# Layer 2's field interactions in a DLRM tower: how its doubled input xk is made on TensorE, and where that step stands

## The chip, the cores and the metric

The kernel runs on one core of one Trainium2 chip. The metric is the device time of one execution in microseconds (us), taken as the median of several runs. TensorE (PE) does matrix products, VectorE (DVE) and GpSimd (POOL) work elementwise, ScalarE (ACT) converts and applies ReLU, SyncE (SP) issues transfers. Each engine takes its own instructions strictly in the order in which they are written, and waits on semaphores that the others raise. Loading a stationary operand into TensorE (PEld) is listed as an engine of its own, since it overlaps the matmuls.

## The reference: what is computed

Thirty-nine embedding tables are looked up for 2048 samples, 16 numbers each. Three layers of a compressed interaction network follow, and then a small dense tower. What matters here is the three layers:

```python
x0 = inputs; xk = inputs            # [samples, 39, 16]
for idx, (W, b) in enumerate([(w0, b0), (w1, b1), (w2, b2)]):
    z = jnp.einsum('bhd,bkd,hks->bsd', x0, xk, W) + b[None, :, None]
    z = jax.nn.relu(z)
    if idx != 2:
        half = z.shape[1] // 2      # 64 of 128
        xk = z[:, :half, :]         # goes into the next layer
        direct.append(z[:, half:, :])
    else:
        direct.append(z)
logit = jnp.sum(jnp.concatenate(direct, axis=1), axis=-1)
h = jnp.concatenate([logit, dense_ctx], axis=1)
y = relu(relu(h @ W_top1 + b_top1) @ W_top2 + b_top2) @ W_top3
```

So a layer multiplies every field of x0 with every row of xk, and contracts the products with a weight matrix. Layer 1 needs layer 0's result, and layer 2 needs layer 1's.

## The kernel before

**Tiles and stages.** The samples go in 16 blocks of 128, and each block in 4 tiles (`q` = 0 to 3) of 4 of the 16 embedding dimensions, so a tile has 512 columns and there are 64 tiles. In a tile, VectorE makes products of 128 partitions by 512 columns, two such chunks in one instruction ("a group", 1,024 columns), and TensorE contracts them into one PSUM bank. Layers 1 and 2 have 20 chunks, in 10 groups, and layer 0 has 7 chunks in 4 groups.

**Three kinds of group** (the table `KINDS`). A group `N` is multiplied in full float32, which TensorE does as two recorded matmuls per chunk. A group `G` or `V` is split: ScalarE rounds the products to float32r (`product_hi`, `high_part`, L581), and GpSimd (`G`, L444) or VectorE (`V`, L748) makes what was rounded off (`product_lo`). TensorE then does three single-pass matmuls per chunk: hi times the weights' high part (L905), hi times the weights' low part (L907), and lo times the high part (L868). The kinds are `GVNN` for layer 0, `NGVGNGVGNN` for layer 1 and `NGVGNGVGNG` for layer 2. TensorE does a group's low passes one group late: behind the high passes of the next group.

**The order of a tile** is written out by hand in `work` of each engine. TensorE contracts layer 1 of this tile, then layer 0 of the next tile, then layer 2 of this tile. VectorE multiplies in the same order. Layer 0 of the next tile stands between layers 1 and 2 so that TensorE has work while layer 1's result is turned into layer 2's input. Small steps stand beside them, on fixed tiles of a block: on TensorE `dense_3` and `turn` around layer 1's end for `q` = 1 and 2, `dense_1` in front of layer 2 for `q` = 0, and `turn` in front of it for `q` = 1.

**xk.** A product needs xk's 64 rows on 128 partitions, each row twice. ScalarE applies bias and ReLU to the first 64 partitions of the PSUM bank (`feed`), and a matmul with a constant matrix of zeros and ones writes the doubled xk into a PSUM bank (`feed_twice`). For layer 1 it is a single float32r pass (L857): ScalarE writes a rounded copy (`xk_parts[0:64]`, L589) and a full copy (`xk[1][0:64]`, L592), VectorE subtracts the one from the other into `xk_parts[64:128]` (`xk_low_part`, L755), and the matmul adds the two halves as it doubles them. VectorE does that low part ahead of group 6 of layer 2. For layer 2 it is one float32 matmul (L860, two records) of `xk_once`, which ScalarE writes once (L592). It stands on TensorE behind group 0 of layer 0 (the arguments `0, 2, tile` of `contract`), and VectorE's first product of layer 2 waits for it.

**Between layer 0 and layer 2 on VectorE** stand `sum_2` (L788, for `q` = 0, 2, 3), on `q` = 0 also `logits` (L797, twice), and for `q` = 1, 2, 3 `sum_10` (L783). `sum_10` waits for ScalarE's `direct_1` (L604), which reads the other 64 partitions of layer 1's bank right behind `feed`.

**GpSimd** does its low parts in order, with the gathers of the next blocks' embeddings (L436) in between.

Of the kernel before, what the change touches and what calls it, by code (L numbers as in the profile page):

```python
# [26 lines left out]
HALF = 64  # L27
SIZE = 128
P = 128
# [174 lines left out]
def build(nc, t):  # L204
# [5 lines left out]
    with ExitStack() as ctx:  # L210
# [66 lines left out]
        xk = [None, ps("xk1", [P, COLS]), ps("xk2", [P, COLS])]  # L277
        xk_once = sb("xk_once", [P, COLS])
        twice = sb("twice", [P, P])
        xk_parts = sb("xk_parts", [P, COLS], fp32r)  # L280
# [45 lines left out]
        xk_once_ready = [None, sem("xk1_once_ready"), sem("xk2_once_ready")]  # L326
        xk1_parts_ready = sem("xk1_parts_ready")
        xk_ready = [None, sem("xk1_ready"), sem("xk2_ready")]
# [13 lines left out]
        def _(sp):  # L342
            sp.dma_start(ids_all[:], t["ids"].rearrange("(i p) f -> p i f", p=P)).then_inc(ids_loaded, 16)
            sp.dma_start(ident[:], t["ident"]).then_inc(ident_loaded, 16)
            sp.dma_start(twice[:], t["twice"]).then_inc(twice_loaded, 16)
            sp.dma_start(logit_10[:], t["twice_parts"]).then_inc(twice_loaded, 16)
# [75 lines left out]
        def _(pool):  # L422
# [24 lines left out]

            nc.gpsimd.memset(xk_once[0:HALF, :], 0.0)
            nc.gpsimd.memset(wt1_ctx[:, :], 0.0)
# [45 lines left out]
        def _(act):  # L495
# [88 lines left out]
            def feed(layer, q, contracted):  # L584


                act.wait_ge(product_used, contracted)
                if layer == 0:
                    nc.scalar.activation(xk_parts[0:HALF, :], z_of(q)[0:HALF, :], ACT.Relu,  # L589
                                         bias=bias[layer][0:HALF, :])  # L590
                to = xk[1][0:HALF, :] if layer == 0 else xk_once[HALF:P, :]
                nc.scalar.activation(to, z_of(q)[0:HALF, :], ACT.Relu,  # L592
                                     bias=bias[layer][0:HALF, :]).then_inc(xk_once_ready[layer + 1], 1)
# [112 lines left out]
        def _(dve):  # L706
            dve.wait_ge(cin_w_loaded, 16 * (2 * BANDS + 2 + 2 * (2 * PIECES + 1)))
            nc.vector.tensor_add(w0_sum, w0_sum, w0_swapped).then_inc(w0_summed, 1)
            dve.wait_ge(twice_loaded, 16 * 2)
            nc.vector.tensor_copy(twice_parts[:], logit_10[:])  # L710
# [41 lines left out]
            def xk_low_part(layer, tile):  # L752

                dve.wait_ge(xk_once_ready[layer], tile + 1)
                nc.vector.tensor_tensor(xk_parts[HALF:P, :], xk[layer][0:HALF, :],  # L755
                                        xk_parts[0:HALF, :].bitcast(fp32), ALU.subtract)\
                    .then_inc(xk1_parts_ready, 1)

# [46 lines left out]
            def work(i, first=False, last=False):  # L805
                for q in range(TILES):
# [15 lines left out]
                    if q > 0:  # L822
                        sum_10(i, q)
                    dve.wait_ge(xk_ready[2], tile + 1)
                    make(i, second_layer, None, tile + 1 if next_zeroth else None)
# [9 lines left out]
        def _(pe):  # L835
# [17 lines left out]
            def feed_twice(layer, tile):  # L853

                if layer == 1:
                    pe.wait_ge(xk1_parts_ready, tile + 1)
                    last = nc.tensor.matmul(xk[1][:, :], twice_parts[:, :], xk_parts[:, :], start=True, stop=True)  # L857
                else:
                    pe.wait_ge(xk_once_ready[2], tile + 1)
                    last = nc.tensor.matmul(xk[2][:, :], twice[:, :], xk_once[:, :], start=True, stop=True)  # L860
                last.then_inc(xk_ready[layer], 1)

# [84 lines left out]
            pe.wait_ge(w_twin_loaded, 16 * 2)  # L947
            pe.wait_ge(twice_loaded, 16 * 2)
            pe.wait_ge(zeroed, 1)
# [3 lines left out]
            def work(i, first=False, last=False):  # L953
                for q in range(TILES):
# [7 lines left out]
                    if next_zeroth:  # L962
                        contract(i, next_zeroth, tile + 1, q + 1, 0, 2, tile)
                    else:
                        feed_twice(2, tile)
# [55 lines left out]
```

## Time and profile before

| | us |
|---|---|
| median of 3 runs | 2508.75 (2505.78 to 2508.99) |
| the profiled execution, its own time | 2502.06 |
| its span, from first to last instruction | 2500.2 |
| mean granted TensorE clock | 0.998 |

| engine | busy us | share of the span |
|---|---|---|
| TensorE | 2412.0 | 96% |
| TensorE, weight loads | 1593.4 | 64% |
| VectorE | 2282.4 | 91% |
| ScalarE | 1321.8 | 53% |
| GpSimd | 2137.7 | 85% |

The chain of work that ended last runs over TensorE for 93% of the span. A matmul's record is longer than its distance to the next one, since matmuls are pipelined: their cost is read from the distance of two starts.

### The profile page before, as it was taken

Reading aid. Unit: us, or ns where it says so; the run is one execution under the profiler, and the core shown is the slowest. Engines: PE = TensorE matmul, PEld = TensorE weight load, DVE = VectorE, ACT = ScalarE, POOL = GpSimd, SP = SyncE. Lnnn points to the kernel's source line nnn. Section 1 sums busy time; section 2 is a strip of 40 time slices with the busy share of each in tenths; the row PEclk is TensorE's granted clock in tenths of the full one; section 3 lists DMA queues with packets and bytes.
Section 4 is the critical chain, followed back from the end, with each engine's and each line's share of the span. In section 5 each row is a group of like instructions: output and inputs, shape, how many; then the busy total and the mean of one; then the engine's idle time right before and its main releaser. Section 6 shows DMA issues by size and latency. Waiting matters only on the chain.

```text
span 2500.2 us, 31925 instructions
## 1 busy us (share of the span) xinstructions
PE 2412.0 (96%) x8832; PEld 1593.4 (64%) x8832; DVE 2282.4 (91%) x2074; ACT 1321.8 (53%) x1568; POOL 2137.7 (85%) x1303
## 2 busy tenths in 40 slices
PE   0799999999999999999999999999999999999998
PEld 0466666666666666666666666666666666666665
DVE  1699899898989989899898989989899898989986
ACT  1355555555555555555555555555555555555543
POOL 6899899898989989899898989989899898987654
PEclk9999999999999999999999999999999999999999
DMA  3745655554645636655555645635555555645631
GB/s 96 250 154 217 221 184 184 207 202 182 235 152 204 231 136 220 220 180 188 205 203 183 235 152 204 231 134 221 217 184 187 208 199 184 235 149 205 229 127 73
DMA packets 119943, 476.77 MB, mean 191 GB/s; under 512 B 22997, under 2 KB 55398, under 8 KB 79659
## 3 DMA queue, kind: packets, MB, share of 16 engines
q1 hardware_dynamic: 90784, 466.64, 50.3%
q0 software_dynamic: 19968, 5.15, 2.0%
q10 hardware_dynamic: 9163, 4.64, 0.7%
q8 instruction: 13, 0.21, 0.0%
q14 instruction: 15, 0.12, 0.0%
HBM read 468.55 MB, written 7.74 MB: 190 GB/s over the span
## 4 chain that ended last, share of the span: by engine, by line
PE 93%; POOL 4%; issue 1%; DVE 1%; DMA 1%; ACT 0%; POOLq 0%; DVEq 0%
PE z_bank L892 36%; PE z_bank L905 17%; PE z_bank L868 17%; PE z_bank L907 16%; POOL gathered_x L436 3%; PE xk L860 2%; PE side L924 2%; PE side L932 1%; POOL product_lo L444 1%; PE side L850 1%; PE xk L857 1%; DVE products L741 1%; DMA x_bcast<-x0t_scratch 0%; PE side L939 0%; DMA ids_all<-in_ids 0%
## 5 line engine op out<-in xcount | busy, mean ns | idle before, releaser
L444 POOL TENSOR_TENSOR product_lo<-products,product_hi 128x1024 fp32r<-128x1024 f32 (+1 forms) x640 | 1523.5, 2396 | 197.1 <-ACT product_hi L581 184.0
L741 DVE TENSOR_TENSOR products<-xk,x_bcast 128x1024 f32<-128x1024 f32 x1024 | 1210.2, 1216 | 15.5 <-PE xk L860 7.6
L581 ACT CAST product_hi<-products 128x1024 fp32r<-128x1024 f32 (+1 forms) x640 | 672.1, 1050 | 762.0 <-DVE products L741 742.2
L892 PE MATMUL z_bank<-products,w_whole 128*128 128x512 f32 (+1 forms) x2176 | 1026.7, 594 | 3.0 <-DVE products L741 3.0
L905 PE MATMUL z_bank<-product_hi,w_hi 128*128 128x512 f32 (+1 forms) x1920 | 826.9, 442 | 18.1 <-ACT product_hi L581 18.1
L436 POOL DMA_INDIRECT gathered_x<-in_tbl,ids_now x624 | 608.2, 975 | 143.6 <-issue 127.8
L868 PE MATMUL z_bank<-product_lo,w_hi 128*128 128x512 f32 (+1 forms) x1920 | 726.1, 459 | 0.3
L907 PE MATMUL z_bank<-product_hi,w_lo 128*128 128x512 f32 (+1 forms) x1792 | 702.9, 392 | 0.0
L892 PEld LDWEIGHTS z_bank<-products,w_whole 128*128 128x128 f32 (+1 forms) x2176 | 407.4, 189 | 309.9 <-issue 263.8
L868 PEld LDWEIGHTS z_bank<-product_lo,w_hi 128*128 128x128 f32 (+1 forms) x1920 | 360.7, 189 | 208.8 <-issue 152.6
L905 PEld LDWEIGHTS z_bank<-product_hi,w_hi 128*128 128x128 f32 (+1 forms) x1920 | 361.7, 188 | 147.2 <-issue 65.3
L907 PEld LDWEIGHTS z_bank<-product_hi,w_lo 128*128 128x128 f32 (+1 forms) x1792 | 337.8, 188 | 119.6 <-issue 53.9
L748 DVE TENSOR_TENSOR product_lo<-split_products,product_hi 128x1024 fp32r<-128x1024 f32 (+1 forms) x320 | 389.0, 1216 | 0.0
L581 ACT CAST product_hi<-split_products 128x1024 fp32r<-128x1024 f32 (+1 forms) x320 | 324.6, 1014 | 62.9 <-DVE split_products L741 41.7
L741 DVE TENSOR_TENSOR split_products<-xk,x_bcast 128x1024 f32<-128x1024 f32 x256 | 312.7, 1221 | 0.3
L741 DVE TENSOR_TENSOR products<-x_stack_now,x_pair 117x1024 f32<-117x1024 f32 (+1 forms) x192 | 193.9, 1038 | 29.8 <-ACT x_stack_now L573 29.8
L592 ACT ACTIVATE xk_once<-z_bank,bias 64x512 f32<-64x512 f32 x64 | 43.7, 683 | 231.8 <-PE z_bank L892 231.8
L783 DVE TENSOR_TENSOR block_sum<-direct 128x512 f32<-128x512 f32 x16 | 11.1, 693 | 93.8 <-ACT direct L604 93.8
L788 DVE TENSOR_TENSOR block_sum<-block_sum,direct 128x512 f32<-128x512 f32 x48 | 91.0, 1896 | 5.1 <-ACT direct L615 5.1
L741 DVE TENSOR_TENSOR split_products<-x_stack_now,x_pair 117x1024 f32<-117x1024 f32 x64 | 78.3, 1224 | 0.0
L850 PE MATMUL side<-ident,gathered_x 128*128 128x128 f32 (+1 forms) x128 | 20.6, 286 | 56.6 <-DMA gathered_x<-in_tbl,ids_now 56.6
L860 PE MATMUL xk<-xk_once,twice 128*128 128x512 f32 x128 | 69.0, 620 | 0.8 <-ACT xk_once L592 0.8
(41 smaller groups left out, 698.3 us busy)
## 6 DMA issues: line engine op xcount, KB each, us to landing
x_bcast<-x0t_scratch SPq DMA_DIRECT2D x256, 1024.0 KB, 5.7
x_pair<-x0t_scratch SPq DMA_DIRECT2D x64, 1638.0 KB
x_bcast<-x0t_scratch SPq DMA_DIRECT2D x64, 768.0 KB, 4.8
x_bcast<-x0t_scratch SPq DMA_DIRECT2D x64, 256.0 KB, 4.7
x_stack<-x0t_scratch SPq DMA_DIRECT2D x64, 234.0 KB
gathered_x<-in_tbl,ids_now POOLq DMA_INDIRECT x624, 3.5
x0t_scratch<-x0t SPq DMA_DIRECT2D x16, 256.0 KB
x0t_scratch<-x0t SPq DMA_DIRECT2D x16, 160.0 KB
```

Of the source, the lines that this page charges most:

```text
L436: pool.indirect_dma_start(gathered_x[:, f * DIM:(f + 1) * DIM], None, tables[f][:, :], bass.IndirectOffsetOnAxis(ids_now[:, f:f + 1], 0))\
L444: nc.gpsimd.tensor_tensor(product_lo[0:r, at, 0:group.n, :], product_of(i, group, group.c, group.n), product_hi[0:r, at, 0:group.n, :].bit ...
L581: nc.scalar.copy(product_hi[0:r, at, 0:group.n, :], product_of(i, group, group.c, group.n))\
L741: last = nc.vector.tensor_tensor(product_of(i, group, c, n), a.unsqueeze(1).broadcast_to([r, n, COLS]), b, ALU.mult)
L748: nc.vector.tensor_tensor(product_lo[0:r, at, 0:group.n, :], product_of(i, group, group.c, group.n), product_hi[0:r, at, 0:group.n, :].bit ...
L788: nc.vector.tensor_add(block_sum_2[:, :], block_sum_2[:, :], direct_2[:, :]).then_inc(summed_2, 1)
L860: last = nc.tensor.matmul(xk[2][:, :], twice[:, :], xk_once[:, :], start=True, stop=True)
L868: last = nc.tensor.matmul(z_now, w_hi[0:r, at, :], product_lo[0:r, part_slot(i, group), c - group.c, :], start=False, stop=(ends and c == ...
L892: last = nc.tensor.matmul(z_now, w_whole[0:r, place[which, c], :], product_of(i, group, c, 1)[:, 0, :], start=(c == 0), stop=(ends and lat ...
L905: nc.tensor.matmul(z_now, w_hi[0:r, at, :], hi, start=(c == 0), stop=False)
L907: nc.tensor.matmul(z_now, w_lo[0:r, at, :], hi, start=False, stop=False)
L924: last = nc.tensor.matmul(side[:, m * P:(m + 1) * P], w[:, m * P:(m + 1) * P], x, start=(n == 0), stop=(n == len(parts) - 1))
```

## The change

Layer 2's xk is now made as layer 1's is. ScalarE writes a rounded copy and a full copy (two activations where there was one), VectorE makes the low part in front of its first product of layer 2, and TensorE adds the two by one float32r pass. That pass stands behind group 1 of layer 0 instead of group 0. The buffers `xk_once` and `twice`, their load and their clearing are gone.

```diff
-        xk_once = sb("xk_once", [P, COLS])
-        twice = sb("twice", [P, P])
...
-        xk1_parts_ready = sem("xk1_parts_ready")
+        xk_parts_ready = [None, sem("xk1_parts_ready"), sem("xk2_parts_ready")]
...
-            sp.dma_start(twice[:], t["twice"]).then_inc(twice_loaded, 16)
...
-            nc.gpsimd.memset(xk_once[0:HALF, :], 0.0)
...
                 act.wait_ge(product_used, contracted)
-                if layer == 0:
-                    nc.scalar.activation(xk_parts[0:HALF, :], z_of(q)[0:HALF, :], ACT.Relu,
-                                         bias=bias[layer][0:HALF, :])
-                to = xk[1][0:HALF, :] if layer == 0 else xk_once[HALF:P, :]
-                nc.scalar.activation(to, z_of(q)[0:HALF, :], ACT.Relu,
+                nc.scalar.activation(xk_parts[0:HALF, :], z_of(q)[0:HALF, :], ACT.Relu, bias=bias[layer][0:HALF, :])
+                nc.scalar.activation(xk[layer + 1][0:HALF, :], z_of(q)[0:HALF, :], ACT.Relu,
                                      bias=bias[layer][0:HALF, :]).then_inc(xk_once_ready[layer + 1], 1)
...
-                    .then_inc(xk1_parts_ready, 1)
+                    .then_inc(xk_parts_ready[layer], 1)
...
                     if q > 0:
                         sum_10(i, q)
+                    xk_low_part(2, tile)
                     dve.wait_ge(xk_ready[2], tile + 1)
...
-                if layer == 1:
-                    pe.wait_ge(xk1_parts_ready, tile + 1)
-                    last = nc.tensor.matmul(xk[1][:, :], twice_parts[:, :], xk_parts[:, :], start=True, stop=True)
-                else:
-                    pe.wait_ge(xk_once_ready[2], tile + 1)
-                    last = nc.tensor.matmul(xk[2][:, :], twice[:, :], xk_once[:, :], start=True, stop=True)
-                last.then_inc(xk_ready[layer], 1)
+                pe.wait_ge(xk_parts_ready[layer], tile + 1)
+                nc.tensor.matmul(xk[layer][:, :], twice_parts[:, :], xk_parts[:, :], start=True, stop=True)\
+                    .then_inc(xk_ready[layer], 1)
...
                     if next_zeroth:
-                        contract(i, next_zeroth, tile + 1, q + 1, 0, 2, tile)
+                        contract(i, next_zeroth, tile + 1, q + 1, 1, 2, tile)
```

**TensorE, layer 0 of the next tile in a tile of block 0.** Before, from group 0's high passes on (L905 and L907 are passes over `product_hi`, L868 over `product_lo`, L892 full float32, L860 the doubling of layer 2's xk):

```order
L905 MATMUL z_bank<-product_hi,w_hi 128x512
L907 MATMUL z_bank<-product_hi,w_lo 128x512
L905 MATMUL z_bank<-product_hi,w_hi 128x512
L907 MATMUL z_bank<-product_hi,w_lo 128x512
L860 MATMUL xk<-xk_once,twice 128x512
L905 MATMUL z_bank<-product_hi,w_hi 128x512
L907 MATMUL z_bank<-product_hi,w_lo 128x512
L905 MATMUL z_bank<-product_hi,w_hi 128x512
L907 MATMUL z_bank<-product_hi,w_lo 128x512
L868 MATMUL z_bank<-product_lo,w_hi 128x512 x2
L892 MATMUL z_bank<-products,w_whole 128x512 x2
```

The same place in the changed kernel, whose lines stand some ten lower (L895, L897, L858 and L882 are the four kinds of pass, L850 is the doubling):

```order
L895 MATMUL z_bank<-product_hi,w_hi 128x512
L897 MATMUL z_bank<-product_hi,w_lo 128x512
L895 MATMUL z_bank<-product_hi,w_hi 128x512
L897 MATMUL z_bank<-product_hi,w_lo 128x512
L895 MATMUL z_bank<-product_hi,w_hi 128x512
L897 MATMUL z_bank<-product_hi,w_lo 128x512
L895 MATMUL z_bank<-product_hi,w_hi 128x512
L897 MATMUL z_bank<-product_hi,w_lo 128x512
L858 MATMUL z_bank<-product_lo,w_hi 128x512 x2
L850 MATMUL xk<-xk_parts,twice_parts 128x512
L882 MATMUL z_bank<-products,w_whole 128x512 x2
```

The doubling has moved behind six more matmuls: group 1's four high passes and group 0's two low passes.

**VectorE, from the end of layer 0 to the first products of layer 2, on a tile with `q` = 1.** Before (L748 is a low part, L783 `sum_10`, L741 products):

```order
L748 TENSOR_TENSOR product_lo<-split_products,product_hi 117x1024 [waits hi_ready]
L783 TENSOR_TENSOR block_sum<-direct 128x512 [waits z1_evac,z0_evac]
L741 TENSOR_TENSOR products<-xk,x_bcast 128x1024 [waits product_used,xk2_ready]
L741 TENSOR_TENSOR products<-xk,x_bcast 128x1024 [waits lo_ready_pool]
```

In the changed kernel (here L741 is the low part of a group, L776 `sum_10`, L748 `xk_low_part` and L734 the products):

```order
L741 TENSOR_TENSOR product_lo<-split_products,product_hi 117x1024 [waits hi_ready]
L776 TENSOR_TENSOR block_sum<-direct 128x512 [waits z1_evac,z0_evac]
L748 TENSOR_TENSOR xk_parts<-xk,xk_parts 64x512 [waits xk2_once_ready]
L734 TENSOR_TENSOR products<-xk,x_bcast 128x1024 [waits product_used,xk2_ready]
L734 TENSOR_TENSOR products<-xk,x_bcast 128x1024 [waits lo_ready_pool]
```

The new low part stands behind `sum_10`, and the doubling on TensorE now waits for it.

**ScalarE at the end of layer 1.** Before:

```order
L592 ACTIVATE xk_once<-z_bank,bias 64x512 [waits product_used]
L604 ACTIVATE direct<-z_bank,bias 64x512
```

In the changed kernel:

```order
L584 ACTIVATE xk_parts<-z_bank,bias 64x512 [waits product_used]
L585 ACTIVATE xk<-z_bank,bias 64x512
L597 ACTIVATE direct<-z_bank,bias 64x512
```

`direct_1` (before L604, now L597), for which `sum_10` waits, has one more activation in front of it.

## Rows read from the trace of the kernel before

**Rows 1.** The page: busy time and share of the span, by engine.
```profile
PE 2412.0 (96%) x8832; PEld 1593.4 (64%) x8832; DVE 2282.4 (91%) x2074; ACT 1321.8 (53%) x1568; POOL 2137.7 (85%) x1303
```

**Rows 2.** The waits: waiting instruction, releaser, total us, times, longest.
```profile
DVE block_sum L783 <- ACT direct L604: 110.2, 43, 6.5
PE z_bank L892 <- DVE products L741: 3.0, 2, 1.6
```

**Rows 3.** Instruction groups by shape: busy us, mean ns, idle before.
```profile
L860 PE MATMUL xk<-xk_once,twice 128*128 128x512 f32 x128 | 69.0, 620 | 0.8 <-ACT xk_once L592 0.8
L857 PE MATMUL xk<-xk_parts,twice_parts 128*128 128x512 f32 x64 | 25.4, 397 | 2.1 <-DVE xk_parts L755 2.0
```

**Rows 4.** Timeline (start us, duration us, engine, line), q = 3, layer 1's end.
```profile
1417.03 0.68 ACT L604 ACTIVATE direct<-z_bank,bias 64x512 f32<-64x512 f32 x1
...
1417.82 0.69 DVE L783 TENSOR_TENSOR block_sum<-block_sum,direct 128x512 f32<-128x512 f32 x1 [0.18 <-ACT direct L604]
1418.43 2.35 DVE L741 TENSOR_TENSOR products<-xk,x_bcast 128x1024 f32<-128x1024 f32 x2
...
1417.06 1.12 PE L860 MATMUL xk<-xk_once,twice 128*128 128x512 f32 x2
...
1418.94 0.61 PE L868 MATMUL z_bank<-product_lo,w_hi 117*128 117x512 f32 x2
...
1421.58 1.88 PE L892 MATMUL z_bank<-products,w_whole 117*128 117x512 f32 x4
```

**Rows 5.** Timeline, ScalarE at a layer 0's end, with two activations for xk.
```profile
1273.96 0.68 ACT L589 ACTIVATE xk_parts<-z_bank,bias 64x512 fp32r<-64x512 f32 x1
...
1275.20 0.69 ACT L599 ACTIVATE direct<-z_bank,bias 64x512 f32<-64x512 f32 x1
```

**Rows 6.** Timeline at the start, the first xk: low part, doubling, product.
```profile
86.48 0.69 DVE L755 TENSOR_TENSOR xk_parts<-xk,xk_parts 64x512 fp32r<-64x512 f32 x1 [6.86 <-ACT xk L592]
...
87.21 0.19 PEld L857 LDWEIGHTS xk<-xk_parts,twice_parts 128*128 128x128 f32 x1 [2.86 <-DVE xk_parts L755]
...
87.75 1.22 DVE L741 TENSOR_TENSOR products<-xk,x_bcast 128x1024 f32<-128x1024 f32 x1 [0.59 <-PE xk L857]
```

**Rows 7.** Timeline, q = 3, layer 2's end: the last low part and its reader.
```profile
1434.24 2.40 POOL L444 TENSOR_TENSOR product_lo<-products,product_hi 128x1024 fp32r<-128x1024 f32 x1
...
1436.70 0.30 PEld L868 LDWEIGHTS z_bank<-product_lo,w_hi 128*128 128x128 f32 x2 [0.20 <-POOL product_lo L444]
```

**Rows 8.** Timeline, q = 0, layer 1's end and layer 2's start.
```profile
1303.02 2.02 DVE L797 TENSOR_REDUCE logit<-block_sum 128x128 f32<-128x512 f32 x2
1304.97 1.21 DVE L741 TENSOR_TENSOR products<-xk,x_bcast 128x1024 f32<-128x1024 f32 x1
...
1303.13 1.12 PE L860 MATMUL xk<-xk_once,twice 128*128 128x512 f32 x2
...
1311.19 0.59 PE L892 MATMUL z_bank<-products,w_whole 128*128 128x512 f32 x1
```

**Rows 9.** Timeline, q = 1, layer 1's end and layer 2's start.
```profile
1344.40 0.69 DVE L783 TENSOR_TENSOR block_sum<-direct 128x512 f32<-128x512 f32 x1 [6.10 <-ACT direct L604]
1345.48 1.23 DVE L741 TENSOR_TENSOR products<-xk,x_bcast 128x1024 f32<-128x1024 f32 x1 [0.39 <-PE xk L860]
...
1350.10 0.60 PE L892 MATMUL z_bank<-products,w_whole 128*128 128x512 f32 x1
```

**Rows 10.** Timeline, q = 2, layer 1's end and layer 2's last low pass.
```profile
1381.49 0.69 DVE L783 TENSOR_TENSOR block_sum<-block_sum,direct 128x512 f32<-128x512 f32 x1 [0.18 <-ACT direct L604]
1382.31 1.23 DVE L741 TENSOR_TENSOR products<-xk,x_bcast 128x1024 f32<-128x1024 f32 x1
...
1400.59 0.35 PEld L868 LDWEIGHTS z_bank<-product_lo,w_hi 128*128 128x128 f32 x2
```

**Rows 11.** Stretches: length, PE, PEld, DVE, ACT, POOL busy, granted clock (PEclk).
```profile
85.00:89.00 4.00, 0.69 (x2) 0.19 (x1) 1.93 (x3) 1.90 (x3) 3.09 (x4) 1.00 0.85 259
89.00:93.00 4.00, 3.88 (x6) 1.97 (x7) 4.00 (x4) 2.65 (x3) 3.13 (x5) 0.57 0.75 217
```

More of the change, by code:

```diff
@@ L708, in _ @@
             nc.vector.tensor_add(w0_sum, w0_sum, w0_swapped).then_inc(w0_summed, 1)
-            dve.wait_ge(twice_loaded, 16 * 2)
+            dve.wait_ge(twice_loaded, 16)
             nc.vector.tensor_copy(twice_parts[:], logit_10[:])
@@ L947, in _ @@
             pe.wait_ge(w_twin_loaded, 16 * 2)
-            pe.wait_ge(twice_loaded, 16 * 2)
             pe.wait_ge(zeroed, 1)
@@ L1003 @@
     give("twice_parts", np.repeat(np.tile(np.eye(HALF, dtype=np.float32), (2, 1)), 2, axis=1))
-    give("twice", np.repeat(np.eye(P, HALF, -HALF, dtype=np.float32), 2, axis=1))
     give("context_t", np.asarray(inputs["dense_ctx"]).reshape(BLOCKS, P, CONTEXT).transpose(0, 2, 1))
```

## The prediction

> **What bounds the kernel now.** I read the busy times first. TensorE is busy for 2412.0 of 2500.2 us, VectorE for 2282.4 [rows 1]. The reader is to see two engines near their limit, so anything taken from TensorE is worth something only if VectorE's work still comes in time. Then I read the waits. TensorE's matmuls hardly wait at all: 3.0 us for products in the whole run. VectorE waits 110.2 us for `direct`, ScalarE's reading of layer 1's bank, in front of `sum_10` [rows 2]. So VectorE runs ahead of TensorE, and is held back once a tile by layer 1's end. The distance by which it is ahead at the start of layer 2 decides whether TensorE waits later, and for that I read the timeline of one tile of each q. The tiles repeat so closely that one of each q can stand for its 16.
>
> Call T the start of VectorE's first product of layer 2, and S the start of TensorE's first matmul of layer 2. For q = 3, T is 1418.43 and S is 1421.58 plus two float32 records of 0.43 (four records from there, of which the last two are layer 2's), so 1422.44: VectorE leads by 4.0 us [rows 4]. At the end of the same layer 2, GpSimd's last low part ends at 1434.24 + 2.40 = 1436.64, and TensorE's load for it starts at 1436.70, released by it. The two loads together take 0.30, where two loads in pace take 0.23 + 0.19 = 0.42, so the first was already late by about 0.1 [rows 7]. A lead of 4.0 us is thus exactly what layer 2 uses up: every tenth that T moves against S there is a tenth that TensorE waits at the end of the layer. For q = 2 the pair takes 0.35, so its spare lead is at most 0.1 [rows 10]. For q = 1, T is 1345.48 and S 1350.10, a lead of 4.62 and a spare of 0.6 [rows 9]. For q = 0, where `dense_1` stands in between, it is 1304.97 to 1311.19, a lead of 6.22 and a spare of 2.2 [rows 8].
>
> **The change part by part.**
>
> TensorE saves in the doubling. From the start of L860 (1417.06) to the start of L868 (1418.94) are 1.88 us, in which stand the doubling and group 1's four high passes [rows 4]. A pass in pace takes 0.23 (two starts apart; in rows 7 the same distance is 0.42 less one load of 0.19). So the doubling costs 1.88 - 4 x 0.23 = 0.96 in float32, and 0.23 as one pass. That is 0.73 a tile. The mean lengths of one record say the same order: two of 620 ns, against one of 397 [rows 3]. Times 64 it is 47 us, if TensorE stays the bound.
>
> ScalarE gets one activation more, in front of `direct`. Now L604 starts 0.71 behind the first activation (0.68 long and a short hand-over), and with two of them, as at layer 0's end, the third starts 1275.20 - 1273.96 = 1.24 behind the first [rows 5]. So `direct` comes 1.24 - 0.71 = 0.53 later. The cost on ScalarE itself is nothing: it is busy for 53% [rows 1], and no rounding waits behind it there, since layer 2's products come later. But `sum_10` waits for `direct` in q = 1, 2 and 3, since it starts 0.11 behind its end (1417.71 to 1417.82) [rows 4], so it moves by 0.53 too.
>
> VectorE gets the low part, queued behind `sum_10` for q = 1 to 3, and behind `logits` for q = 0. It takes 0.69 [rows 6], and layer 2's first product is queued behind it. Its output now releases the doubling: the load of L857 starts 0.04 behind its end (87.17 to 87.21), and VectorE's first product 0.58 behind it (87.75) [rows 6]. I take these as they stand; the same instructions in the same form have no reason to be shorter or longer. Between `sum_10`'s end and the low part I take 0.03.
>
> So for q = 1, 2, 3 the new T is the start of `sum_10` + 0.53 + 0.69 + 0.03 + 0.69 + 0.58 = old start + 2.52:
> - q = 3: 1417.82 + 2.52 = 1420.34 against 1418.43: later by 1.91 [rows 4].
> - q = 2: 1381.49 + 2.52 = 1384.01 against 1382.31: 1.70 [rows 10].
> - q = 1: 1344.40 + 2.52 = 1346.92 against 1345.48: 1.44 [rows 9].
> - q = 0: `logits` end at 1303.02 + 2.02 = 1305.04, then 0.03 + 0.69 + 0.58, so 1306.34 against 1304.97: 1.37 [rows 8].
>
> TensorE meanwhile waits at the doubling. It is free for it six passes behind the old place of L860, so 1.4 us later: for q = 3 at 1418.44. The low part is ready at 1417.82 + 0.53 + 0.69 + 0.03 + 0.69 = 1419.76. TensorE's queue is in order, so group 2, group 3 and group 1's low passes stand behind it, though their products have long been made: it stands still for 1.4 us, and its load of 0.19 can't be hidden beside a matmul. For q = 0, the doubling's load starts at 1305.80, its pass some 0.2 later, then come the pass (0.23) and what stood between it and S: 1311.19 - 1303.13 - 0.96 - 6 x 0.23 = 5.72. New S is 1311.95, later by 0.76. The lead is then 5.6, more than the 4.0 which layer 2 needs, so q = 0 loses 0.76 and not 1.37 [rows 8]. For the other three the doubling's wait doesn't decide, but T: what T moves by, less the spare lead, is lost at layer 2's end. Their layer 2 ends later by 1.91 - 0 (q = 3), 1.70 - 0.1 (q = 2), and 1.44 - 0.6 (q = 1). The intermediate waits of layer 2 (for GpSimd's earlier low parts) move by the same amount, but TensorE starts layer 2 later as well, and the last of them is the tightest. Layer 1 of the next tile starts with the same lead as before where T decides, so nothing more is lost there, and nothing is caught up: the next tile's layer 1 end on TensorE, from which `direct` counts, has moved too.
>
> Sum of a block: 0.76 + 0.84 + 1.60 + 1.91 = 5.11 us. Times 16 it is 82 us. The removed load of `twice` and GpSimd's clearing lie in the first microseconds, beside other loads: nothing. The profiled execution took 2502.06, so 2584 by its own measure. The median of the runs shown is 6.7 above it, and the forecast for a median is 2508.75 + 82 = 2590.
>
> Bounds of what before doesn't show, TensorE's wait in a steady tile: below, only the doubling's wait counts (next part), 39 us lost; above, no spare lead is left anywhere and every shift of T counts, (1.37 + 1.44 + 1.70 + 1.91) x 16 = 103 us. I take 82, since rows 7 and 10 show a low part just in time.
>
> **The rivals.**
> - The doubling's wait alone. If GpSimd, which gets 1.4 us to catch up in, delivers layer 2's last low parts earlier against T, S decides for all q. For q = 3 the doubling's load starts at 1419.80, and 0.2 + 0.23 + (1422.44 - 1418.94 - 0.46) = 3.47 later comes S: 1423.27, later by 0.83. The same for q = 2 gives 0.5 and for q = 1 0.3, with 0.76 for q = 0: 2.4 a block, 39 us, 2548. Against it: GpSimd's last low part follows a product of VectorE by ScalarE's rounding and its own 2.40, so it moves with T, whatever GpSimd did before.
> - Faster. TensorE is the bound by rows 1 and 2, and its 0.73 a tile is certain. It is kept if the new T still leaves the needed lead: 47 us, 2462. The point from which it decides is a spare lead at layer 2's start of at least T's shift plus 0.73, so 2.6 us for q = 3. For: VectorE's 110.2 us of idle time could hold 64 low parts of 0.69. Against: that idle time lies in front of `sum_10`, and the low part behind it. For q = 3 the spare is none [rows 7].
> - The clock falls. In 85 to 89 us TensorE was busy for 0.69 of 4 us, and in the next 4 us the granted clock was 0.57 in the mean, so part of that stretch ran at 1.2 GHz instead of 2.4 [rows 11]. Such a stretch costs 4 x 0.43 = 1.7 us of work. The changed kernel has two standstills a tile, of about 1.4 us and 1 us, with dense work around them. If one of them did it in every tile: 64 x 1.7 = 110 us more, 2700; once a block, 27 us more, 2617. Against: 1.4 us is far from 3.3 of 4 idle.
>
> The Trainium skill (TensorE: Matmul & The Clock Gate, section "Part 1: The HAM clock gate") says that the chip halves TensorE's clock after it has been idle and gives it back after sustained work; by that rule alone, short waits between dense work would leave the clock and the sum above as they are, and rows 11 agree as to the fall after a mostly idle stretch.
>
> **How the numbers follow.** 0.78 for the forecast, 0.09 for the doubling's wait alone, 0.05 for the clock, 0.06 for faster, and 0.02 for gains and losses that cancel. The forecast's own range is 2568 to 2606, from 0.3 us either way in each T shift. It is widened to the upper bound, 2612, and below to 2556, half-way to the second case. A change under 0.2%, 5 us, can't be told from none here. Slower by more: 0.78 + 0.09 + 0.05 = 0.92, faster 0.06, the same 0.02.
>
> **What would show it.** In the changed profile TensorE's doubling of layer 2's xk should wait for VectorE's low part in every tile, 1.2 to 1.5 us for q = 0, 2, 3 and less for q = 1, where `dense_3` comes first. VectorE's first product of layer 2 should start about 4 us behind the end of layer 1 on TensorE. A wait of TensorE for GpSimd's last low part of layer 2 should appear in three tiles of four, near 1.1 us for q = 2 and 3 and none for q = 0. VectorE's wait in front of `sum_10` should not vanish. TensorE's busy time should fall by some 40 us while its span grows, and the clock stay near 1. Wrong would be: TensorE not waiting for the low part, `sum_10` not moved by the second activation, or layer 2's end not following T.

## The result

The changed kernel takes 2586.67 us (median of 4 runs, 2585.99 to 2593.09), against 2507.27 us for the kernel before (4 runs, 2504.47 to 2508.99). The ratio is 1.0324, with a 95% interval of 1.0304 to 1.0343: slower by 79 us. Its profiled execution took 2586.44 us, with a span of 2584.6 us, 84.4 longer than before.

The busy times of the changed kernel, which answer to [rows 1]:

```profile
PE 2408.7 (93%) x8768; PEld 1570.6 (61%) x8768; DVE 2330.0 (90%) x2138; ACT 1356.8 (52%) x1632; POOL 2142.8 (83%) x1302
```

TensorE and GpSimd have about the busy time that they had, in a longer span. VectorE got 48 us, 64 low parts of 0.69 and a little, and ScalarE 35 us, its 64 activations. The waits of the changed kernel (waiting instruction, releaser, total us, times, longest):

```profile
DVE block_sum L776 <- ACT direct L597: 113.2, 33, 6.9
PE xk L850 <- DVE xk_parts L748: 89.5, 111, 3.5
...
PEld z_bank L858 <- POOL product_lo L441: 29.7, 74, 1.6
```

The kernel before had next to no waits of TensorE [rows 2]. Now it waits in 111 doublings of 128 (the two layers' doublings have one line), and 74 times for GpSimd's low parts. VectorE still waits for `direct` as long as before, so its idle time has not taken up the new work. Nearly all of that idle time, 94 of 110 us before and 92 of 113 now, lies in the tiles with q = 1, where it is some 6 us each time [rows 9]; for q = 2 and 3 VectorE was idle there for only 0.18 before [rows 4, 10], and for q = 0 no `sum_10` stands there. The same stretch as in [rows 4], a tile with q = 3, in the timeline of the changed kernel (start us, duration us, engine, line):

```profile
1460.44 0.68 ACT L584 ACTIVATE xk_parts<-z_bank,bias 64x512 fp32r<-64x512 f32 x1 [2.56 <-PE z_bank L882]
...
1461.69 0.69 ACT L597 ACTIVATE direct<-z_bank,bias 64x512 f32<-64x512 f32 x1
...
1462.47 0.69 DVE L776 TENSOR_TENSOR block_sum<-block_sum,direct 128x512 f32<-128x512 f32 x1 [0.63 <-ACT direct L597]
1463.20 0.68 DVE L748 TENSOR_TENSOR xk_parts<-xk,xk_parts 64x512 fp32r<-64x512 f32 x1
1464.56 1.22 DVE L734 TENSOR_TENSOR products<-xk,x_bcast 128x1024 f32<-128x1024 f32 x1 [0.68 <-PE xk L850]
...
1462.07 0.61 PE L858 MATMUL z_bank<-product_lo,w_hi 117*128 117x512 f32 x2
1463.94 0.50 PE L850 MATMUL xk<-xk_parts,twice_parts 128*128 128x512 f32 x1 [1.25 <-DVE xk_parts L748]
1464.27 1.88 PE L882 MATMUL z_bank<-products,w_whole 117*128 117x512 f32 x4
```

Counted from the first activation, `direct` ends at 1.94 instead of 1.39, `sum_10` starts at 2.03 instead of 1.50, the low part at 2.76, the doubling at 3.50, and VectorE's first product at T = 4.12 instead of 2.11. Further on in the same tile, TensorE stands still twice inside layer 2:

```profile
1472.04 0.61 PE L858 MATMUL z_bank<-product_lo,w_hi 128*128 128x512 f32 x2
1473.34 0.50 PE L850 MATMUL xk<-xk_parts,twice_parts 128*128 128x512 f32 x1 [0.68 <-DVE xk_parts L748]
...
1472.60 0.69 DVE L748 TENSOR_TENSOR xk_parts<-xk,xk_parts 64x512 fp32r<-64x512 f32 x1
...
1482.86 0.30 PEld L858 LDWEIGHTS z_bank<-product_lo,w_hi 128*128 128x128 f32 x2 [0.51 <-POOL product_lo L441]
```

The first is at the other doubling, of layer 1's next xk, which stands behind group 3 of layer 2: from its predecessor (1472.04, two passes of 0.23) it should have started at 1472.5, and it starts at 1473.34. The matmul behind it starts another 0.34 later, where a pass in pace takes 0.23, so 0.95 are lost there. The second is at GpSimd's last low part, as in [rows 7], now 0.36 long by the starts of the matmuls around it. That load starts at 1482.86, and VectorE's first product at 1464.56: 18.30 between them. Before it was 1436.70 - 1418.43 = 18.27 [rows 4, 7]. In the medians the distance is 18.27 to 18.29 for q = 1, 2 and 3 of the changed kernel, and 18.26 and 18.27 for q = 3 and 2 before. So layer 2's end hangs on T by a fixed distance.

By q, in medians over the tiles of the middle of the run (us; T and S from the first activation; the last column is from one tile's first activation to the next one's):

| q | T before, after | S before, after | lead before, after | period before, after |
|---|---|---|---|---|
| 0 | 2.55, 4.04 | 8.79, 9.47 | 6.2, 5.4 | 40.48, 41.14 |
| 1 | 2.61, 4.15 | 7.22, 7.37 | 4.6, 3.2 | 37.12, 38.11 |
| 2 | 2.32, 4.12 | 6.43, 6.88 | 4.1, 2.8 | 36.32, 38.07 |
| 3 | 2.11, 4.12 | 6.11, 6.87 | 4.0, 2.75 | 36.11, 38.17 |

A block grew from 150.03 to 155.49, by 5.46 us, which times 16 is 87; the spans differ by 84.4, since the first and the last block lack some of the steps.

### The profile page after: what moved, and what is told of

It is laid out like the page before. It is cut to its first block and busy times, and to the rows that moved or that the text cites. A ratio compares the mean times of both kernels' runs of the same rounds, so it can differ in the third digit from the quotient of the medians.

```text
span 2584.6 us, 31923 instructions
## 1 busy us (share of the span) xinstructions
PE 2408.7 (93%) x8768; PEld 1570.6 (61%) x8768; DVE 2330.0 (90%) x2138; ACT 1356.8 (52%) x1632; POOL 2142.8 (83%) x1302
## 5 line engine op out<-in xcount | busy, mean ns | idle before, releaser
L734 DVE TENSOR_TENSOR products<-xk,x_bcast 128x1024 f32<-128x1024 f32 x1024 | 1206.5, 1213 | 47.5 <-PE xk L850 43.7
L882 PE MATMUL z_bank<-products,w_whole 128*128 128x512 f32 (+1 forms) x2176 | 1026.3, 594 | 2.8 <-DVE products L734 2.8
L895 PE MATMUL z_bank<-product_hi,w_hi 128*128 128x512 f32 (+1 forms) x1920 | 801.5, 428 | 15.4 <-ACT product_hi L577 15.4
L858 PE MATMUL z_bank<-product_lo,w_hi 128*128 128x512 f32 (+1 forms) x1920 | 730.2, 461 | 3.8 <-POOL product_lo L441 1.1
L897 PE MATMUL z_bank<-product_hi,w_lo 128*128 128x512 f32 (+1 forms) x1792 | 702.7, 392 | 0.0
L882 PEld LDWEIGHTS z_bank<-products,w_whole 128*128 128x128 f32 (+1 forms) x2176 | 407.2, 189 | 305.4 <-issue 270.0
L858 PEld LDWEIGHTS z_bank<-product_lo,w_hi 128*128 128x128 f32 (+1 forms) x1920 | 356.5, 189 | 229.0 <-issue 151.0
L895 PEld LDWEIGHTS z_bank<-product_hi,w_hi 128*128 128x128 f32 (+1 forms) x1920 | 361.6, 188 | 132.3 <-issue 48.1
L897 PEld LDWEIGHTS z_bank<-product_hi,w_lo 128*128 128x128 f32 (+1 forms) x1792 | 337.3, 188 | 106.6 <-issue 38.6
L741 DVE TENSOR_TENSOR product_lo<-split_products,product_hi 128x1024 fp32r<-128x1024 f32 (+1 forms) x320 | 387.5, 1211 | 0.0
L734 DVE TENSOR_TENSOR split_products<-xk,x_bcast 128x1024 f32<-128x1024 f32 x256 | 312.5, 1221 | 0.1
L734 DVE TENSOR_TENSOR products<-x_stack_now,x_pair 117x1024 f32<-117x1024 f32 (+1 forms) x192 | 193.2, 1033 | 27.6 <-ACT x_stack_now L569 27.6
L584 ACT ACTIVATE xk_parts<-z_bank,bias 64x512 fp32r<-64x512 f32 x128 | 87.2, 681 | 220.6 <-PE z_bank L882 220.6
L850 PE MATMUL xk<-xk_parts,twice_parts 128*128 128x512 f32 x128 | 62.6, 489 | 89.7 <-DVE xk_parts L748 89.5
L850 PEld LDWEIGHTS xk<-xk_parts,twice_parts 128*128 128x128 f32 x128 | 23.9, 187 | 138.6 <-DVE xk_parts L748 138.0
L781 DVE TENSOR_TENSOR block_sum<-block_sum,direct 128x512 f32<-128x512 f32 x48 | 94.0, 1958 | 5.1 <-ACT direct L608 5.1
L748 DVE TENSOR_TENSOR xk_parts<-xk,xk_parts 64x512 fp32r<-64x512 f32 x128 | 87.6, 684 | 12.0 <-ACT xk L585 8.0
L776 DVE TENSOR_TENSOR block_sum<-direct 128x512 f32<-128x512 f32 x16 | 11.1, 692 | 92.3 <-ACT direct L597 92.3
```

The source lines that it names most:

```text
L734: last = nc.vector.tensor_tensor(product_of(i, group, c, n), a.unsqueeze(1).broadcast_to([r, n, COLS]), b, ALU.mult)
L741: nc.vector.tensor_tensor(product_lo[0:r, at, 0:group.n, :], product_of(i, group, group.c, group.n), product_hi[0:r, at, 0:group.n, :].bit ...
L781: nc.vector.tensor_add(block_sum_2[:, :], block_sum_2[:, :], direct_2[:, :]).then_inc(summed_2, 1)
L858: last = nc.tensor.matmul(z_now, w_hi[0:r, at, :], product_lo[0:r, part_slot(i, group), c - group.c, :], start=False, stop=(ends and c == ...
L882: last = nc.tensor.matmul(z_now, w_whole[0:r, place[which, c], :], product_of(i, group, c, 1)[:, 0, :], start=(c == 0), stop=(ends and lat ...
L895: nc.tensor.matmul(z_now, w_hi[0:r, at, :], hi, start=(c == 0), stop=False)
```

## The experiments

Three theories were put against each other. T: the loss is VectorE's later start T of layer 2, which is late by `direct`, by the low part and by the hand-over, as far as TensorE's lead has no spare. D: the loss is TensorE's standing still at the doubling. L: the loss is VectorE's load. All times are medians, beside the kernel before on the same chip; its median was 2503.7 to 2504.7.

**One part alone: the second activation.**

```diff
+                if layer == 1:
+                    nc.scalar.activation(unused[0:HALF, :], z_of(q)[0:HALF, :], ACT.Relu, bias=bias[layer][0:HALF, :])
```

> The kernel before with one part of the change alone: ScalarE runs one more 64x512 activation behind the one that writes xk_once and in front of direct, into a buffer that nobody reads. Layer 2's xk is still doubled in float32 and waits for nothing new. Theory T (the loss comes from the later start of VectorE's layer 2, of which 0.53 us is direct coming later): sum_10 starts 0.53 later for q = 1, 2, 3, T moves by 0.5 (q = 3), 0.3 (q = 2) and 0.03 (q = 1), less spare leads of 0, 0.1 and 0.6: 0.75 us a block, 12 us slower, 2519. Theory D (TensorE's standing still at the doubling is the loss): nothing in front of the doubling moves, no change, 2507. Theory L (VectorE's load is the loss): VectorE does no more, no change.

Measured: 2520.37 against 2503.70, ratio 1.0062 (1.0046 to 1.0079), 16 us. T moved by 0.69 (q = 3), 0.48 (q = 2) and 0.21 (q = 1); the doubling stood where it stood. D and L said nothing would change: D falls here as the sole cause. T moved by 0.2 more than expected for all three, since the activations stand 0.70 apart here and `direct` comes 0.70 later; in the changed kernel it comes 0.54 later.

**One part alone: VectorE's extra subtraction.**

```diff
+                    nc.vector.tensor_tensor(unused[HALF:P, :], w_whole[0:HALF, 0:4, :].rearrange("p c s -> p (c s)"),
+                                            w_whole[0:HALF, 4:8, :].rearrange("p c s -> p (c s)"), ALU.subtract)
                     dve.wait_ge(xk_ready[2], tile + 1)
```

> The kernel before with another part alone: VectorE runs one more 64x512 subtraction behind sum_10 (behind logits for q = 0), of constants into a buffer that nobody reads. The doubling doesn't wait for it. Theory T: T moves by 0.6 (q = 3), 0.4 (q = 2), 0.1 (q = 1), 0.6 (q = 0), less spare leads of 0, 0.1, 0.6 and 2.2: 0.9 us a block, 15 us slower, 2522. Theory D: no change. Theory L (64 low parts of 0.6 us are simply added to a nearly full engine): 38 us slower, 2546.

Measured: 2526.65 against 2503.70, ratio 1.0086 (1.0069 to 1.0103), 23 us. T moved by 0.80, 0.67, 0.33 and 0.79 for q = 3, 2, 1, 0, and only q = 2 and 3 lost time (0.63 and 0.86 us; the period of q = 0 and 1 stayed at 40.48 and 37.12). The same instruction costs nothing in two tiles and 0.9 in another, by the lead that is there: L falls as the sole cause, and T's spare leads are shown.

**The place of the doubling.**

```diff
-                        contract(i, next_zeroth, tile + 1, q + 1, 1, 2, tile)
+                        contract(i, next_zeroth, tile + 1, q + 1, 0, 2, tile)
```

> The changed kernel with the doubling behind group 0 of layer 0, where it stood before, instead of group 1. TensorE comes to it 1.4 us earlier and waits for the low part 1.4 us longer. Theory T: T doesn't move. S comes 1.4 us later, so the lead grows by 1.4, to 4.1 for q = 2 and 3 (about what layer 2 needs: no loss beyond 0.15), 4.6 for q = 1 (0.6 lost) and for q = 0 all of 1.4 is lost: 2.3 us a block, 36 us more than the changed kernel, 2623. Theory D: 1.4 us more in each of the 64 tiles, 88 us, 2675. Theory L: no change from the changed kernel, 2587.

Measured: 2667.72 against 2503.70, ratio 1.0649 (1.0631 to 1.0667). T said 2623, D 2675. D's number is near, but not its reason, as the tiles show. The profile has what T lacked in its clock column. Four stretches of that kernel's trace (length, PE, PEld, DVE, ACT, POOL busy, granted clock, DMA share, GB/s), around the doubling of a tile with q = 1 and of one with q = 3:

```profile
1422.90:1426.30 3.40, 1.50 (x8) 0.76 (x5) 1.37 (x2) 1.96 (x4) 0.94 (x1) 1.00 0.51 190
1426.30:1429.70 3.40, 3.40 (x8) 2.68 (x9) 2.61 (x3) 0.22 (x1) 0.00 (x0) 0.50 0.00 0
1502.90:1506.30 3.40, 0.79 (x4) 0.33 (x3) 1.38 (x2) 1.67 (x3) 2.70 (x3) 1.00 0.76 315
1506.30:1509.70 3.40, 3.40 (x12) 2.17 (x13) 2.91 (x3) 0.52 (x1) 0.95 (x1) 1.00 0.15 44
```

Behind the first wait TensorE runs at 0.50, 1.2 GHz, and gets 8 records done where it gets 12 behind the second, at 2.4 GHz. In all, the clock is at half 34 times in this trace, for 121 us, against 4 times, for 16 us, in the changed kernel; 30 of the 34 lie in the middle of the run. Tiles with such a stretch and tiles of the same q without one differ by 1.6 to 1.7 us in their period, so the 30 cost about 49 us. The tiles without one show the rest. Their periods are 42.40, 38.60, 38.16 and 38.20 for q = 0 to 3, against 41.15, 38.11, 38.07 and 38.17 in the changed kernel: 1.25, 0.49, 0.09 and 0.03 more, 30 us in all. T had said 1.4, 0.6, 0.15 and 0.15, 36 us. D had said 1.4 in each of them, and for q = 3 the wait grew by 1.4 us and cost nothing. 2587 + 30 + 49 = 2666, against 2668 measured. The waits at the two doublings themselves, in the timeline of this kernel:

```profile
1426.22 0.75 PE L850 MATMUL xk<-xk_parts,twice_parts 128*128 128x512 f32 x1 [1.91 <-DVE xk_parts L748]
...
1506.16 0.50 PE L850 MATMUL xk<-xk_parts,twice_parts 128*128 128x512 f32 x1 [2.61 <-DVE xk_parts L748]
```

The longer wait is the one that the full clock follows. TensorE is idle for 1.9 us in the tiles with q = 1, 2.2 with q = 2, 2.4 with q = 0 and 2.6 with q = 3, and the half clock came in 12, 12, 4 and 2 of some 16 tiles each. So the length of the wait alone does not settle it, and no run here separates what does.

**The low part in front of `sum_10`.**

```diff
+                    xk_low_part(2, tile)
                     if q > 0:
                         sum_10(i, q)
-                    xk_low_part(2, tile)
```

> The changed kernel with VectorE's new low part in front of sum_10 instead of behind it (for q = 0 it stays behind logits). It then waits only for the two activations and starts 1.3 us behind layer 1's end instead of 2.8. Theory T: T is 2.75 (q = 3), 2.95 (q = 2) and 3.25 (q = 1) behind the first activation, against 2.11, 2.32 and 2.61 in the kernel before, less spare leads 0, 0.1 and 0.6: 0.65 + 0.5 + 0.05 lost, with 0.66 for q = 0 as measured in the changed kernel: 1.9 us a block, 30 us slower than before, 2537. Theory D: the doubling hardly waits in three tiles of four, so 0.73 x 48 = 35 us are gained there and 11 lost for q = 0: 2483. Theory L: no change from the changed kernel, 2587.

Measured: 2538.22 against 2503.70, ratio 1.0135 (1.0118 to 1.0152), 34 us over before and 48 under the changed kernel, with the same instructions on every engine. T is 2.79, 3.30 and 3.34 for q = 3, 2, 1. D had said faster than before, L no change. In the timeline of this kernel (q = 3) the low part now comes first; `sum_10` then runs while the doubling is handed over, and `direct` costs nothing any more:

```profile
1433.14 2.38 POOL L441 TENSOR_TENSOR product_lo<-products,product_hi 117x1024 fp32r<-117x1024 f32 x1
...
1433.88 2.20 DVE L781 TENSOR_TENSOR block_sum<-block_sum,direct 128x512 f32<-128x512 f32 x1
1436.11 0.68 DVE L748 TENSOR_TENSOR xk_parts<-xk,xk_parts 64x512 fp32r<-64x512 f32 x1
1436.83 0.69 DVE L776 TENSOR_TENSOR block_sum<-block_sum,direct 128x512 f32<-128x512 f32 x1
1437.47 1.23 DVE L734 TENSOR_TENSOR products<-xk,x_bcast 128x1024 f32<-128x1024 f32 x1
```

That 2538 stands 1 us from T's 2537 is in part luck. T had counted from 2507 for the kernel before, which took 2503.7 here. For q = 2 the product was expected at 2.95 and came at 3.31, and a block of the middle of the run grew by 2.5 us over before, where 1.9 were expected. VectorE itself was late: the two activations are written by 1.22, but the low part starts at 1.96 for q = 2 and at 1.40 for q = 3, right behind `sum_2` (L781). The rows show why. `sum_2` took 2.20 us, while `sum_10`, with the same shape, takes 0.69. In the kernel before, in the changed one and in this one, 43 of the 48 `sum_2` start while GpSimd is at a low part, last 0.9 to 2.8 us, and each ends 0.55 to 0.56 behind the end of that low part (here 1433.14 + 2.38 = 1435.52, and 1436.08). The other five take 0.68. So some of VectorE's busy time is time in which GpSimd holds it up, and when it reaches the new step depends on where GpSimd stands. The loss of the changed kernel is not this: `sum_10` still waits for `direct` there, for 0.12 (q = 2) and 0.6 us (q = 3).

**The end of layer 2: a G group moved to layer 1.**

```diff
-KINDS = {0: "GVNN", 1: "NGVGNGVGNN", 2: "NGVGNGVGNG"}
+KINDS = {0: "GVNN", 1: "NGVGNGVGNG", 2: "NGVGNGVGNN"}
```

In the kernel before:

> The kernel before with one G group moved from the end of layer 2 to the end of layer 1 (kinds NGVGNGVGNG for layer 1 and NGVGNGVGNN for layer 2; the same number of each kind per tile). Layer 2 then doesn't end on a low part of GpSimd's. Theory T: the lead that layer 2 needs falls from 4.0 to about 2.8, but before had 4.0 and hardly waited, so nothing is won; layer 1 starts with a lead of 4.5 and needs about 3.4. No change, 2504 to 2507. Theory D and theory L: no change either.

Measured: 2510.11 against 2503.98, ratio 1.0029 (1.0019 to 1.0040), 6 us slower where none was expected. The trace has the place: the period of q = 2 grew from 36.32 to 36.92, the others by less than 0.1, and at the end of the layer 1 in it TensorE now loses 0.6 us waiting for the low part of the moved group.

In the changed kernel:

> The changed kernel with the same exchange of one G group. Everything up to T stays as in the changed kernel. Theory T: TensorE's wait at the end of layer 2 (0.85, 1.3 and 1.3 us for q = 1, 2, 3) goes, since a lead of 2.75 is nearly enough now; what stays is the shift of S measured in the changed kernel, 0.68 + 0.15 + 0.45 + 0.76 = 2.0 us a block, 33 us slower than before: 2537. If the low parts at layer 1's end, which now follow each other closer, come late, up to 1 us a tile of it is lost again, 2600. Theory D: the wait at the doubling stays, so no change from the changed kernel, 2587. Theory L: no change from the changed kernel, 2587.

Measured: 2611.53, ratio 1.0425 (1.0408 to 1.0442). A miss: even beyond the worse branch. It told what the prediction had wrong, though. T was as in the changed kernel (4.12 for q = 2 and 3), and layer 2 no longer ended on a low part, but TensorE still waited 0.9 us in it, at the doubling of layer 1's xk behind group 3. Layer 1 behind q = 2 took 15.76 us on TensorE instead of 14.71. S of q = 0 came at 10.33 instead of 9.47, and at about 12.0 in the 8 tiles in the middle of the run in which the half clock followed TensorE's wait of 2.05 us at the doubling (12 times and 43 us in the whole run). By the periods, q = 0 and q = 2 lost 0.8 and 0.7 against the changed kernel and q = 1 and 3 won 0.4 and 0.5 back, about 10 us in all; each of the 8 stretches cost 1.7, about 13 us more.

**q = 0 too: the low part between the two reduces of `logits`** (with the low part in front of `sum_10`).

```diff
...
                 for out, sums in ((logit_10, block_sum_10), (logit_2, block_sum_2)):
+                    if between is not None and out is logit_2:
+                        xk_low_part(2, between)
...
```

> The low part in front of sum_10 for q = 1, 2, 3 (as in the run before) and, for q = 0, between the two reduces of logits instead of behind them. Theory T: only q = 0 changes against the run with the low part first: the doubling's load at 2.4 instead of 3.4 behind the first activation, S 1.0 earlier, the lead still above 5: 16 us less than 2538, 2522. Theory D: 1.0 us a block, 16 us, too. Theory L: no change from 2538.

Measured: 2523.27 against 2503.98, ratio 1.0078 (1.0062 to 1.0095). S of q = 0 is 8.51, 0.96 earlier; everything else stayed. That is the best version with the one-pass doubling and the old table.

**Both together.**

> The last one and the exchange of one G group together. Theory T: S stands against the kernel before at -0.3 (q = 0), -0.65, -0.4 and -0.55, and the leads of 2.75 to 5 are nearly enough everywhere: 1.9 us a block gained, 30 us faster than before, 2474. With low parts late at layer 1's end up to 1 us a tile more, 2540. Theory L (VectorE's load decides): VectorE does what it does in the changed kernel, so 2587.

Measured: 2538.83, ratio 1.0146 (1.0129 to 1.0163): the expectation's side case, low parts that come late, so not what was hoped for.

**The wait in the middle of layer 2.** After the miss above, the doubling of layer 1's next xk was moved.

```diff
-                        contract(i, second_layer, tile, q, 3, 1, tile + 1)
+                        contract(i, second_layer, tile, q, 5, 1, tile + 1)
```

> The changed kernel with the doubling of layer 1's next xk behind group 5 of layer 2 on TensorE instead of group 3. In the changed kernel TensorE waits there 0.9 us of the 1.3 that it waits in layer 2 (q = 2, 3), and 0.35 at GpSimd's last low part. Theory T (the end of layer 2 hangs on T by the last low part, 18.28 us behind T in every run so far): the wait in the middle goes, the one at the last low part grows to 1.3, the time stays at 2587. Theory X (the wait in the middle is the loss): 0.9 + 0.9 + 0.55 a block come back, 37 us less, 2550.

Measured: 2586.24 against 2504.71, ratio 1.0321 (1.0304 to 1.0338): unchanged, as T has it. The waits of this kernel show the exchange:

```profile
PE xk L850 <- DVE xk_parts L748: 63.9, 64, 3.5
...
PE z_bank L858 <- POOL product_lo L441: 38.8, 48, 1.0
```

The doublings' waits fell from 111 to 64, one a tile, and those for GpSimd's low parts now show on TensorE itself, 48 times, three tiles of four. The periods stayed within 0.03 us. So a wait of 0.9 us was removed and nothing gained, because it only stood in front of the one that decides.

**Both waits of layer 2 taken away,** in the kernel with the early low parts: the same move to group 5, and

```diff
-KINDS = {0: "GVNN", 1: "NGVGNGVGNN", 2: "NGVGNGVGNG"}
+KINDS = {0: "GVNN", 1: "NGVGNGVGNN", 2: "NGVGNGVGGN"}
```

> The kernel with the early low parts (2523), with both waits of layer 2 taken away: the doubling of layer 1's xk behind group 5, and layer 2's last two groups exchanged (NGVGNGVGGN), so that the last low part, of group 8, is made right behind group 7's and its readers come last. Theory T: that low part comes some 17.2 us behind T instead of 18.3, which a lead of 2.9 covers; leads are 5.1, 3.2, 2.75 and 2.75, so at most 0.15 us is waited. What is left is S against the kernel before: -0.3, -0.65, -0.4 and -0.55, 1.9 us a block, 30 us faster than before, 2474. Theory L (VectorE's load is the bound): no better than 2523, since VectorE does the same work. If GpSimd is the bound at the end of layer 2 whatever the order, 2523 too.

Measured: 2517.68 against 2504.71, ratio 1.0045 (1.0030 to 1.0060). Only 6 of the expected 49 us came. Layer 2's waits are nearly gone: it lasts 14.55, 14.53, 15.32 and 14.67 us on TensorE instead of 14.55, 15.40, 15.87 and 15.86. But GpSimd's low parts are now late elsewhere, 143 times against 74 in the changed kernel:

```profile
PEld z_bank L861 <- POOL product_lo L441: 72.5, 143, 1.2
```

Layer 1 behind q = 2 takes 15.79 instead of 14.71. And VectorE no longer gets ahead. From T to the end of its next layer 0 it needs 33.2 us without a wait, in this kernel as in the two others. For q = 0, that end used to lie 0.8 us in front of layer 1's end on TensorE; here it lies 0.1 behind it, `sum_2`, the first reduce and the low part follow, and S of q = 0 falls back from 8.51 to 9.48. So with T's waits out of the way VectorE's and GpSimd's load do bound some tiles. Which of the two has to be lightened first was not tried.

**The same two edits in the kernel before.**

> The kernel before with the same two edits of layer 2 (its own float32 doubling of layer 2's xk stays). Theory T: it waited in layer 2 for less than 0.1 us a tile, so these edits win nothing: 2504, within 3 us. The gain of the run beside it is then the doubling's, and not the exchange's.

Measured: 2509.63 against 2504.71, ratio 1.0015 (1.0005 to 1.0024). Nothing won, as expected, but 4 us lost, a little more than the 3 allowed for. The loss is again in the period of q = 2 (36.82 instead of 36.32), where TensorE waits for GpSimd's low parts of layer 1. Why GpSimd is tightest just there was not tried. No version tried beats the kernel before.

## Why the prediction was right, and where it wasn't

The forecast was 2590, and the loss came about in the way that it said: T moved, and layer 2's end with it. One step put TensorE's waits in the wrong place, and some terms were off by a tenth.

**Where VectorE is held back.** The prediction said once a tile, and that 110.2 us of idle time could hold 64 low parts. It is 6.1 us for q = 1 [rows 9], 0.18 for q = 2 and 3 [rows 4, 10], and none for q = 0. The rival "faster" had less for it than it said.

**What TensorE saves,** 0.73 a tile, was taken up by waits for q = 1, 2 and 3; in q = 0's period, 0.66 longer where the wait alone is 1.4, it is to be seen. It is on the high side. With the low part in front of `sum_10`, the pass of q = 1 waits for nothing, and S comes at 6.57 instead of 7.22: 0.65. The float32 doubling takes 0.87 there, and the 0.96 were read from a tile with q = 3, where it starts right behind ScalarE's activation.

**`direct` later by 0.53.** 1.93 against 1.39 behind the first activation: 0.54.

**T.** Forecast later by 1.37, 1.44, 1.70 and 1.91 for q = 0 to 3, measured 1.49, 1.54, 1.80 and 2.01. Each forecast is 0.1 too small, and all by the same term: the first product starts 0.68 behind the low part's end, and the prediction took the 0.58 of the start of the run [rows 6]. That is the size that was off, 0.1 x 3 x 16 = 5 us.

**What is lost of it.** Forecast 0.76, 0.84, 1.60 and 1.91, measured in the periods 0.66, 0.99, 1.75 and 2.06: 5.46 a block for 5.11. For q = 1, 2 and 3 the excess is the 0.1 of T and up to 0.05 of spare lead overrated. For q = 0 the matmul behind the doubling starts 0.39 behind the low part's end, where the sum had 0.47. The median moved by 79.4, the profiled span by 84.4, the forecast was 82. That it came so near is in part luck: 16 blocks of the middle would have lost 87, and that the first and the last block lack some of the steps gave back about what the short term for T had left out. The range isn't what its reason gives, either: 0.3 in each T shift is 14 us either way for the three tiles that hang on T and 19 for all four, not 22 and 16.

**Where TensorE waits.** Here a step failed. At the doubling of layer 2's xk the prediction wanted 1.2 to 1.5 us of waiting for q = 0, 2 and 3. TensorE was idle there for 1.17, 0.81 and 1.25, and 0.54 for q = 1: for q = 2 it had left out `turn`, which stands in front just as `dense_3` does for q = 1. It changed nothing in the time, as T decides there. Inside layer 2, the prediction said that the last wait, for GpSimd's low part, is the tightest, with about 1.1 us at it for q = 2 and 3. At it were 0.4. The other 0.9 were at the doubling of layer 1's next xk, whose low part VectorE makes ahead of group 6, so it hangs on T as well, and the prediction had not listed it. The end of layer 2 was right all the same: both hang on T, and the last one is reached later (the run with the move to group 5 shows it). It did matter as soon as the last low part was taken away: the exchange of groups failed by it.

**TensorE's busy time** should have fallen by some 40 us and fell by 3.3. A matmul's record starts with its load (the load of the doubling starts at 1463.93, the record at 1463.94) and is longer than the pass in pace, 0.50 for a distance of 0.23. In pace the tail lies under the next record; at a wait nothing lies on it, and it counts as busy. By an estimate from the 40 us that are missing over the 185 waits above, this is some 0.2 us at each. So a wait is better read from starts.

**The clock.** Its mean was 0.997, so that rival didn't come about in this kernel. It did in the one with the doubling behind group 0, where TensorE is idle for 1.9 to 2.6 us instead of 0.5 to 1.25, and each stretch cost 1.6 to 1.7 us there, about the 1.7 that the prediction had worked out from [rows 11]. The Trainium skill (TensorE: Matmul & The Clock Gate, section "HAM oscillation — how this bites in real kernels") describes repeated waits after each of which the array starts at half its clock; the rows at 1426.30 and 1506.30 show half the clock behind one wait, and the full one behind another, longer wait at the same place of a tile.

## What to carry to other kernels

An engine that waits before a step has room only for work that doesn't itself stand behind that wait. Put the step that another engine must carry on first, and let what nobody waits for run during the hand-over: the same instructions cost 48 us less here. On a chain from one engine's result over two others and back, count every hand-over, and compare the sum with the lead that the consumer really has at its tightest later point, not with idle shares. When a chain grows, list all later waits that hang on the same start; removing one that isn't last gives nothing.

## What the runs showed of the hardware

From the end of VectorE's low part over the one-pass doubling to VectorE's first product are 0.68 us in the steady tiles and 0.58 in the first, though the pass waited in both; where the 0.1 comes from is open. A pass that has waited starts 0.34 in front of the next matmul, one in pace 0.23.

Waits of TensorE of 1.9 to 2.6 us, one in each tile, brought 30 stretches at 1.2 GHz, about two a block, which cost 1.6 to 1.7 us each beside the wait's own length. In the changed kernel, waits of 0.5 to 1.25 us a little later in each tile brought none in the middle of the run.

VectorE's 128x512 float32 addition of two operands in SBUF took 0.68 us when GpSimd was not at a low part. When it was, the addition ended 0.55 to 0.56 us behind the low part's end, 43 times of 43 in each of three kernels, and counted as busy for up to 2.8 us.
